# Self-attention scores from three bf16 parts of query and key, spread over the 128 rows by transfers, and a first stage in 27 slots

## The chip, the core and the metric

The kernel runs on one core of one Trainium2 chip. The metric is the device time of one execution in microseconds; several runs are given by their median. The engines are PE (TensorE, the matrix product), DVE (VectorE), ACT (ScalarE), POOL (GpSimd) and SP (SyncE, which issues the transfers).

## The reference

One decoder layer over a batch of 8 sequences of 256 rows and 256 columns, with a context of 1601 rows and 64 columns for each:

```python
x = x + self_attention(layernorm(x), wq, wk, wv, wo)        # 16 heads of 16 columns, causal
x = x + latent_cross_attention(layernorm(x), ctx, Wq, w_kc_q, w_kc_kv, W_qr, W_kr, Wo)
x = x + ffn(layernorm(x), w_gate, w_up, w_down)             # ternary weights, 8 bit activations

q, k, v = (x @ w.T for w in (wq, wk, wv))                   # each 8 x 256 x 16 heads x 16
scores = einsum('bqhd,bkhd->bhqk', q, k) / sqrt(16)
att = softmax(where(causal, scores, -inf))
out = einsum('bhqk,bkhd->bqhd', att, v).reshape(B, S, 256) @ wo.T
```

Everything is float32. The change touches how `scores` is computed, and the order of the work ahead of the first batch.

## The kernel before

**The steady part.** A batch is 4 quarters of the 16 cross-attention heads, and a quarter is 13 tiles of context rows: 52 steps, numbered 0 to 51, the same on every engine. In a step PE computes the scores of one tile into `p_sc` (lines 1545 and 1546), chunks of the row maxima of the next quarter into `p_mx` (1528), whose three banks DVE empties with a maximum each (1159), and in some steps the products of two earlier tiles with the context into `p_pv` (1555). ACT takes the exponentials into `probs` (905), POOL adds them up (652). Behind this main work every engine does side work at steps named by tables: `A_PE`, `A_ACT`, `A_DVE`, `A_POOL` give the self-attention of the next batch (`a_side`), `D_PE` and so on the output projection and the ffn of the batch before (`d_side`). Seven of the eight batches carry the self-attention of the next. All of the side work shares two PSUM banks, `p_side`; a use waits until the one before in that bank was emptied (`side_full`, `side_out`).

**The self-attention of a batch.** x1T, then kq: PE projects key and query (1406) into one bank each, and ACT copies the key to `kTs`. A head has 16 columns, that is 16 of the 128 rows. Its scores are taken as a product over all 128 rows: `qm` holds the query of each head with the other heads' rows set to zero, eight heads by ACT (`qm0` to `qm3`, line 755), eight by POOL (`mask`, line 613). The scores go in 12 groups, s0 to s11 (`scores`): of each four heads one group has the first 128 queries against 128 keys, and two groups have two heads each with the second 128 queries against 256 keys. Each head is a float32 product (1368) and a bf16 product that adds the causal mask (1369). Then come the row maximum on DVE (m, 1059), the exponentials on ACT (e, 769), the reciprocal on DVE (r, 1068), the normalisation on POOL (n, 621), transposes on PE (t, 1377), and the product with v (pv). `S_AT` gives the step of each group on PE and DVE, e follows one step later, r and n two, t three.

**SP** issues, per quarter, the transfers of the reciprocal sums (452 to 458) and the row of maxima for the next quarter (445).

**The first stage** has no main work to hide under. In it PE folds the cross-attention weights: for each of eight pairs of heads `fold` has four stages (transposes; two projections; two more; the last products), with ACT emptying each. It quantises and transposes the ffn weights (`ff_transposes`, with DVE rounding), rotates the context (`rope`, POOL), and does the self-attention of batch 0. PE and ACT follow 34 slots (`SLOTS`): a folding stage in each of the first 32, self-attention from slot 13 on, groups from slot 16. After the slots come the query projection of quarter 0, its 32 chunks of maxima, and the row of maxima. `fold_loads` are 13 transfers for a pair, into two sets of buffers.

```python
S_AT = (10, 12, 14, 16, 17, 19, 21, 22, 24, 26, 27, 29)
pe.matmul(o[:, j * w:(j + 1) * w], qm[:, h, qt * P:(qt + 1) * P], kTs[:, h // 8, 0:w], start=True, stop=False)
ins = pe.matmul(o[:, (j + 1) * w - P:(j + 1) * w], identb[:, :], causal[:, :], start=False, stop=True)
```

## Time and profile before

| | |
|---|---|
| median of 3 runs | 1683.32 us (1681.89 to 1685.53) |
| the profiled execution | 1685.9 us, its span 1684.2 us |
| PE busy | 1597.0 us, 95% |
| POOL, DVE, ACT busy | 1093.3, 971.6, 886.3 us |
| first stage, up to the first step's scores | 176.7 us |
| one batch of the steady part | 191.5 us |

The span runs from the first to the last instruction; the execution's time has 1.7 us more around it. Busy time of PE is from pipelined products whose durations overlap: two records of 0.4 us can stand 0.2 us apart. Where the cost of a product matters it is read from start to start.

### The profile page before, as it was taken

The numbers are of one execution on the slowest core, as the hardware profiler recorded it, in microseconds if no ns is written. First come the engines' busy times: TensorE is split into PE (matmuls) and PEld (weight loads), VectorE is DVE, ScalarE is ACT, GpSimd is POOL, SyncE is SP. The second block draws the span as 40 slices with busy tenths as digits, with TensorE's granted clock in tenths as the row PEclk, the third lists the DMA queues.
The fourth block names the chain that finished last, engine by engine and source line by source line (L and its number), as shares of the span: only waits on it lengthen the run. The fifth ranks groups of instructions, "written<-read, shape, count | busy, mean of one in ns | idle before, by whom it ended". The sixth has DMA issues, their size and how long they took to land.

```text
span 1684.2 us, 23878 instructions
## 1 busy us (share of the span) xinstructions
PE 1597.0 (95%) x7919; PEld 978.0 (58%) x7934; DVE 971.6 (58%) x1861; ACT 886.3 (53%) x1998; POOL 1093.3 (65%) x1000
## 2 busy tenths in 40 slices
PE   5888999999999999999999999999999999999996
PEld 3554556656665656566665656656665666556543
DVE  5214565655567565666567465665557565675645
ACT  2552456554655456555555456555556455554463
POOL 3120586668766786568766786568767686676772
PEclk9897899999999999999999999999999999999998
DMA  7320000000000000000000000000000000000000
GB/s 176 92 61 1 0 8 1 24 7 8 7 23 14 7 7 9 16 14 7 7 23 7 14 8 1 23 14 7 7 23 7 14 7 1 7 14 7 14 7 13
DMA packets 59029, 29.88 MB, mean 18 GB/s; under 512 B 39324, under 2 KB 54684, under 8 KB 58908
## 3 DMA queue, kind: packets, MB, share of 16 engines
q1 hardware_dynamic: 58908, 28.36, 6.3%
q8 instruction: 65, 1.06, 0.3%
q14 instruction: 56, 0.46, 0.1%
HBM read 25.86 MB, written 2.22 MB: 17 GB/s over the span
## 4 chain that ended last, share of the span: by engine, by line
PE 73%; issue 13%; ACT 6%; POOL 4%; DVE 2%; DMA 1%; SPq 0%; ACTq 0%; POOLq 0%
PE p_pv L1555 19%; PE p_mx L1528 10%; PE p_sc L1545 10%; PE p_sc L1546 8%; PE p_side L1368 6%; PE p_side L1469 3%; PE p_mx L1517 3%; ACT ps L769 2%; POOL acc L652 2%; PE p_side L1377 2%; PE p_side L1406 2%; PE p_side L1437 1%; ACT probs L905 1%; PE p_mx L1564 1%; PE p_side L1386 1%
## 5 line engine op out<-in xcount | busy, mean ns | idle before, releaser
L1159 DVE TENSOR_REDUCE pmax<-p_mx 128x1 f32<-128x402 f32 x1024 | 546.7, 571 | 316.8 <-PE p_mx L1528 305.0
L652 POOL TENSOR_TENSOR acc<-acc,probs 128x512 f32<-128x512 f32 x512 | 639.8, 1278 | 91.3 <-ACT probs L905 90.1
L905 ACT ACTIVATE probs<-p_sc 128x512 f32<-128x512 f32 (+1 forms) x832 | 468.9, 597 | 408.3 <-PE p_sc L1546 407.3
L1555 PE MATMUL p_pv<-probs,kv 128*64 128x512 f32 (+1 forms) x1664 | 406.4, 606 | 0.0
L1545 PE MATMUL p_sc<-Q,K 128*128 128x512 f32 (+1 forms) x832 | 372.0, 447 | 3.6 <-ACT probs L905 2.4
L1528 PE MATMUL p_mx<-K,Q 128*128 128x402 f32 x1024 | 334.5, 371 | 6.1 <-ACT sums L745 2.4
L1546 PE MATMUL p_sc<-Q,K 128*128 128x512 f32 (+1 forms) x832 | 328.8, 395 | 0.0
L1528 PEld LDWEIGHTS p_mx<-K,Q 128*128 128x128 f32 x1024 | 182.1, 190 | 173.5 <-issue 117.3
L621 POOL TENSOR_TENSOR ps<-ps,s_inv 128x512 f32<-128x512 f32 x96 | 119.7, 1247 | 133.6 <-DVE s_inv L1068 133.1
L1555 PEld LDWEIGHTS p_pv<-probs,kv 128*64 128x64 f32 (+1 forms) x1664 | 99.6, 136 | 182.8 <-issue 130.9
L1545 PEld LDWEIGHTS p_sc<-Q,K 128*128 128x128 f32 (+1 forms) x832 | 153.8, 185 | 74.2 <-ACT probs L905 23.1
L1546 PEld LDWEIGHTS p_sc<-Q,K 128*128 128x128 f32 (+1 forms) x832 | 154.5, 186 | 9.4
L1179 DVE TENSOR_TENSOR acc<-acc,probs 128x1024 f32<-128x1024 f32 (+1 forms) x95 | 135.8, 1430 | 27.5 <-ACT probs L905 14.3
L1368 PE MATMUL p_side<-kTs,qm 128*128 128x256 f32 (+1 forms) x512 | 121.9, 353 | 29.4 <-ACT ps L769 27.7
L1059 DVE TENSOR_REDUCE s_nm<-p_side 128x2 f32<-128x512 f32 (+1 forms) x96 | 66.4, 692 | 115.9 <-PE p_side L1369 115.6
L1368 PEld LDWEIGHTS p_side<-kTs,qm 128*128 128x128 f32 x512 | 78.6, 190 | 57.0 <-ACT ps L769 38.2
L769 ACT ACTIVATE ps<-p_side,s_nm 128x128 f32<-128x128 f32 (+1 forms) x256 | 103.9, 419 | 2.0 <-DVE s_nm L1059 1.8
L649 POOL TENSOR_TENSOR acc<-probs 128x512 f32<-128x512 f32 x64 | 80.3, 1275 | 25.4 <-ACT probs L905 25.4
L627 POOL CAST Q<-Q 64x1024 fp32r<-64x1024 f32 x32 | 33.0, 1030 | 97.7 <-ACT Q L745 97.7
L745 ACT ACTIVATE pT<-p_side 128x512 f32<-128x512 f32 (+2 forms) x105 | 62.7, 597 | 52.5 <-PE p_side L1377 50.3
L1151 DVE TENSOR_TENSOR Q<-p_mx,Q 64x512 fp32r<-64x512 f32 x64 | 44.1, 690 | 62.8 <-ACT Q L745 62.3
L574 POOL TENSOR_SCALAR ln_vea<-ln_mva 128x2 f32<-128x2 f32 x8 | 1.9, 231 | 105.5 <-DVE ln_mva L1043 105.5
(270 smaller groups left out, 1699.3 us busy)
## 6 DMA issues: line engine op xcount, KB each, us to landing
sums<-r_dram SPq DMA_DIRECT2D x62, 128.0 KB, 2.9
kv_in<-in_ctx_dram SPq DMA_DIRECT2D x8, 384.0 KB
x_in<-in_x_dram SPq DMA_DIRECT2D x8, 256.0 KB, 3.4
out_dram<-xn SPq DMA_DIRECT2D x7, 256.0 KB, 2.2
qm<-in_L_ffn_w_gate_dram SPq DMA_DIRECT2D x2, 512.0 KB, 4.6
probs<-in_L_xattn_Wq_dram SPq DMA_DIRECT2D x8, 128.0 KB, 2.2
probs<-in_L_xattn_Wo_dram SPq DMA_DIRECT2D x8, 128.0 KB, 2.4
ctxT<-in_L_xattn_Wq_dram SPq DMA_DIRECT2D x8, 128.0 KB, 2.2
```

The source lines that it names most:

```text
L621: pool.tensor_tensor(v, v, s_inv[:, n, 0:nh].unsqueeze(2).to_broadcast([P, nh, w]), ALU.mult).then_inc(s_norm, 1)
L649: pool.tensor_tensor(a[:, cs], probs[:, slot(b, q, 0), cs], probs[:, slot(b, q, 1), cs], ALU.add).then_inc(add_pool[s], 1)
L652: pool.tensor_tensor(a[:, cs], a[:, cs], probs[:, slot(b, q, t), cs], ALU.add).then_inc(add_pool[s], 1)
L769: ins = act.activation(ps[n % 2][:, j * w:(j + 1) * w], a_bank(f"s{n}")[:, j * w:(j + 1) * w], ACT.Exp, bias=s_nm[:, n, j:j + 1], accum_ou ...
L905: act.activation(probs[0:m, slot(b, q, t), s * QC:(s + 1) * QC], p_sc[0:m, s, :], ACT.Exp).then_inc(p_ready[s], 1)
L1159: dve.tensor_reduce(pmax[q % 2][:, c // 4, c % 4:c % 4 + 1], m_bank("mx", b, q, c)[:, 0:CH], AX.X, ALU.max).then_inc(m_out[M_BANK["mx", b, ...
L1179: dve.tensor_tensor(a[0:m, :], a[0:m, :], probs[0:m, slot(b, q, t), :], ALU.add).then_inc(add_dve, 1)
L1368: pe.matmul(o[:, j * w:(j + 1) * w], qm[:, h, qt * P:(qt + 1) * P], kTs[:, h // 8, 0:w], start=True, stop=False)
L1528: pe.matmul(m_bank("mx", b, q, c)[:, 0:CH], Q1[q % 2][:, r * P:(r + 1) * P], K1[bp][:, CH_AT[k]:CH_AT[k] + CH], start=True, stop=True).the ...
L1545: pe.matmul(p_sc[0:m, s, :], K1[bp][:, ks], Q1[q % 2][:, cs], start=True, stop=False)
L1546: pe.matmul(p_sc[0:m, s, :], K2[bp][:, ks], Q2[q % 2][:, cs], start=False, stop=True).then_inc(sc_full[s], 1)
L1555: ins = pe.matmul(p_pv[s * DC:(s + 1) * DC, :], kv[bp][0:m, t, 0:DC], probs[0:m, slot(b, q, t), s * QC:(s + 1) * QC], start=t == 0, stop=t ...
```

## The change

Key and query are each split into three bf16 parts: high (ACT's copy of the projection in bf16), middle (the rest, which DVE takes from PSUM, again in bf16 by ACT) and low (POOL). The score is the sum over eight pairs of parts, `TERMS`. The columns of the projections are put in another order (rows of a part are then column by column of the head, eight heads each), so that one transfer moves a part of all 16 heads to 16 rows: `qx` and `kx` hold in rows 16r to 16r+15 the parts of pair r. Sixteen transfers fill them (`spread`), each of 128 KB, issued by SP in step order behind the reciprocal sums of quarter 3 of the batch before. One bf16 product over 128 rows then is the head's score. `qm`, `kTs`, `qTs`, `headcol` and the masked copies go; `q_part`, `k_part`, `k_left` and `q_left` lie in buffers that are free then. v goes from step 4 to 5; s0 from step 10 to 11, s1 from 12 to 13; what follows a group follows it.

The first stage is put in 27 slots: self-attention of batch 0 starts in slot 0, its groups stand in slots 4 to 15, folding runs beside them (for pair n stage 1 in slot 3n+1, stages 0 and 2 in 3n+3, stage 3 in 3n+5), with three sets of buffers and DVE emptying stage 1 of six pairs. POOL takes over the rounding of the ffn weights (`ff_quantise`). The query projection stands in slot 21, the 32 chunks in slots 22 to 26. SP's transfers follow that order.

```diff
+TERMS = ((0, 0), (0, 1), (1, 0), (1, 1), (0, 2), (2, 0), (1, 2), (2, 1))
-S_AT = (10, 12, 14, 16, 17, 19, 21, 22, 24, 26, 27, 29)
+S_AT = (11, 13, 14, 16, 17, 19, 21, 22, 24, 26, 27, 29)
...
+            def spread(b):
+                sp.wait_ge(side_full[A_BANK["s11"]], a_at(b - 1, "s11"))
+                sp.wait_ge(side_full[D_BANK["dn1"]], d_at(b - 3, "dn1"))
+                for part, ready in ((0, kq_high), (1, kq_mid), (2, kq_low)):
+                    for n, (wide, parts) in enumerate(((kx, k_part), (qx, q_part))):
+                        sp.wait_ge(ready, at(ready, b, n + 1))
+                        for r, term in enumerate(TERMS):
+                            if term[1 - n] == part:
+                                sp.dma_start(wide[HD * r:HD * (r + 1), :, :], parts[part]).then_inc(kq_spread, 16)
...
+            def low_parts(b):
+                for n, (left, parts) in enumerate(((k_left, k_part), (q_left, q_part))):
+                    pool.wait_ge(kq_mid, at(kq_mid, b, n + 1))
+                    pool.tensor_tensor(parts[2], left, parts[1], ALU.subtract).then_inc(kq_low, 1)
...
                 if name == "kq":
+                    act.wait_ge(kq_spread, at(kq_spread, b, 0))
+                    act.wait_ge(side_full[A_BANK["op"]], a_at(b - 1, "op"))
                     act.wait_ge(side_full[A_BANK["kT"]], a_at(b, "kT"))
-                    evac(kTs[:, :, :], a_bank("kT")).then_inc(side_out[A_BANK["kT"]], 1)
+                    evac(k_part[0], a_bank("kT")).then_inc(kq_high, 1)
                     act.wait_ge(side_full[A_BANK["qT"]], a_at(b, "qT"))
-                    act.wait_ge(qm_ready, at(qm_ready, b, 0))
-                    evac(qTs[:, :], a_bank("qT")[:, S:2 * S])
+                    act.activation(q_part[0], a_bank("qT"), ACT.Copy, scale=1.0 / HD ** 0.5).then_inc(kq_high, 1)
+                if name == "parts":
+                    for proj, left, parts in (("kT", k_left, k_part), ("qT", q_left, q_part)):
+                        act.wait_ge(side_out[A_BANK[proj]], a_at(b, proj))
+                        evac(parts[1], left).then_inc(kq_mid, 1)
...
+                if name == "kq":
+                    dve.wait_ge(kq_high, at(kq_high, b, 1))
+                    dve.wait_ge(side_full[A_BANK["x1T"]], a_at(b, "x1T"))
+                    dve.tensor_tensor(k_left, a_bank("kT"), k_part[0], ALU.subtract).then_inc(side_out[A_BANK["kT"]], 1)
+                    dve.wait_ge(kq_high, at(kq_high, b, 2))
+                    dve.wait_ge(side_full[A_BANK["t10"]], a_at(b - 1, "t10"))
+                    dve.scalar_tensor_tensor(out=q_left, in0=a_bank("qT"), scalar=1.0 / HD ** 0.5, in1=q_part[0],
+                                             op0=ALU.mult, op1=ALU.subtract).then_inc(side_out[A_BANK["qT"]], 1)
...
-                    pe.matmul(o[:, j * w:(j + 1) * w], qm[:, h, qt * P:(qt + 1) * P], kTs[:, h // 8, 0:w], start=True, stop=False)
+                    u = h % 8 * KT + h // 8
+                    pe.matmul(o[:, j * w:(j + 1) * w], qx[:, u, qt * P:(qt + 1) * P], kx[:, u, 0:w], start=True, stop=False)
                     ins = pe.matmul(o[:, (j + 1) * w - P:(j + 1) * w], identb[:, :], causal[:, :], start=False, stop=True)
...
-                    if n == 6:
-                        pe.wait_ge(qm_ready, at(qm_ready, b, 1))
                     if n == 0:
-                        pe.wait_ge(side_out[A_BANK["qT"]], a_at(b, "qT"))
+                        pe.wait_ge(kq_spread, at(kq_spread, b, 256))
...
             for s in range(SLOTS):
-                if s < FOLD_STAGES * (NH // 2):
-                    fold(*divmod(s, FOLD_STAGES))
+                for name in FIRST_PE.get(s, ()):
+                    a_side(0, 0, name)
+                if s == FIRST_QUERIES:
+                    pe.wait_ge(fold_mne, 2)
+                    pe.wait_ge(ffw_te, 12)
+                    query_proj(0, 0, 0)
+                if s in FIRST_CHUNKS:
+                    pe.wait_ge(rows_set, 1)
+                    pe.wait_ge(fold_a2e, 14)
+                    for c in FIRST_CHUNKS[s]:
+                        chunk(0, 0, 0, c)
+                for hp, stage in FOLD_AT.get(s, ()):
+                    fold(hp, stage)
```

PE in a steady batch, from the end of step 10's main work to the scores of step 12. Before, group 0 (the last of its four heads is the first row) stands ahead of step 11:

```order
L1368 MATMUL p_side<-kTs,qm 128x128
L1369 MATMUL p_side<-causal,identb 128x128
L1545 MATMUL p_sc<-Q_0,K_0 128x512
L1546 MATMUL p_sc<-Q_0,K_0 128x512
L1545 MATMUL p_sc<-Q_0,K_0 128x512
L1546 MATMUL p_sc<-Q_0,K_0 128x512
L1555 MATMUL p_pv<-probs,kv 64x512 x4
L1535 MATMUL p_mx<-ident,nmax 8x128
L1545 MATMUL p_sc<-Q_0,K_0 65x512
```

Now:

```order
L1603 MATMUL p_sc<-Q_0,K_0 128x512
L1604 MATMUL p_sc<-Q_0,K_0 128x512
L1613 MATMUL p_pv<-probs,kv 64x512 x4
L1593 MATMUL p_mx<-ident,nmax 8x128
L1428 MATMUL p_side<-lent 128x128
L1429 MATMUL p_side<-causal,identb 128x128
```

The group moved behind step 11's context products and row of maxima; `lent` is the buffer that holds `qx` and `kx`.

SP in the steady part, from the reciprocal sums of a batch's last quarter to those of the next. Before:

```order
L454 DMA r_dram<-r 128x8
L458 DMA sums<-r_dram 64x512 x2
L445 DMA Q_1<-nmaxT 1x8x128
L452 DMA s<-sums 64x1x8 x2
```

Now, with the sixteen transfers between the sums and the row of maxima:

```order
L486 DMA r_dram<-r 128x8
L490 DMA sums<-r_dram 64x512 x2
L471 DMA lent<-attT 16x8x512 x6
L471 DMA lent<-k_rest 16x8x512 x3
L471 DMA lent<-attT 16x8x512 x3
L471 DMA lent<-k_rest 16x8x512 x2
L471 DMA lent<-attT 16x8x512 x2
L477 DMA Q_1<-nmaxT 1x8x128
L484 DMA s<-sums 64x1x8 x2
```

PE in the first stage, behind the transposes of the small weights. Before, folding comes first:

```order
L1615 MATMUL p_side<-ident,acc 128x128 x8
L1654 MATMUL p_sc<-ident,probs 64x128
L1657 MATMUL p_sc<-ident,probs 128x128 x4
L1663 MATMUL p_pv<-probs 128x256
L1664 MATMUL p_pv<-probs 64x256
```

Now the projections of batch 0 come first, and folding begins with stage 1:

```order
L1673 MATMUL p_side<-ident,acc 128x128 x8
L1457 MATMUL p_side<-ident,xn 128x128 x4
L1466 MATMUL p_side<-x1T,wkT 128x256 x4
L1466 MATMUL p_side<-x1T,wqT 128x256 x4
L1722 MATMUL p_pv<-probs 128x256
L1723 MATMUL p_pv<-probs 64x256
```

## Rows read from the trace of the kernel before

**Rows 1.** The page: busy time of each engine, and PE's two lines of slices.

```profile
PE 1597.0 (95%) x7919; PEld 978.0 (58%) x7934; DVE 971.6 (58%) x1861; ACT 886.3 (53%) x1998; POOL 1093.3 (65%) x1000
...
PE   5888999999999999999999999999999999999996
...
PEclk9897899999999999999999999999999999999998
```

**Rows 2.** Stretches: from:to, length, then each engine's busy us, PE's clock, DMA.

```profile
0.00:176.67 176.67, 138.97 (x656) 84.68 (x657) 64.28 (x111) 69.25 (x202) 32.93 (x51) 0.87 0.31 78
353.30:544.80 191.50, 187.13 (x951) 116.24 (x952) 117.11 (x227) 105.90 (x238) 136.93 (x123) 1.00 0.04 11
544.80:736.20 191.40, 187.05 (x949) 116.13 (x950) 117.13 (x227) 105.85 (x237) 137.01 (x123) 1.00 0.04 12
```

**Rows 3.** Waits of PE (total, times, longest): 353 to 545, 400 to 440, 440 to 480.

```profile
PE p_side L1368 <- ACT ps L769: 3.6, 4, 1.4
...
PE p_side L1368 <- ACT ps L769: 2.2, 3, 1.3
...
PE p_side L1368 <- ACT ps L769: 1.4, 1, 1.4
```

**Rows 4.** Timeline of PE, groups 0 and 1: start, us, engine, line, operation, [idle before].

```profile
396.52 0.22 PE L1369 MATMUL p_side<-causal,identb 128*128 128x128 bf16 x1
...
396.85 0.22 PE L1369 MATMUL p_side<-causal,identb 128*128 128x128 bf16 x1
...
402.52 0.70 PE L1368 MATMUL p_side<-kTs,qm 128*128 128x256 f32 x2 [0.81 <-ACT ps L769]
403.06 0.22 PE L1369 MATMUL p_side<-causal,identb 128*128 128x128 bf16 x1
...
403.60 0.22 PE L1369 MATMUL p_side<-causal,identb 128*128 128x128 bf16 x1
```

**Rows 5.** Timeline of PE: bf16 products in a row; last, line 1506 in 400 to 700.

```profile
529.88 0.62 PE L1498 MATMUL p_side<-identb,pT 128*128 128x128 bf16 x8
531.87 1.05 PE L1506 MATMUL p_side<-wdT,qm 128*128 128x256 bf16 x8
...
L1506 PE MATMUL p_side<-wdT,qm x16: 272/272/284, 531.9 to 542.6; 128*128 128x256 bf16 x16
```

**Rows 6.** Groups of the whole trace by line: busy us, mean ns | idle before.

```profile
L652 POOL TENSOR_TENSOR acc<-acc,probs 128x512 f32<-128x512 f32 x512 | 639.8, 1278 | 91.3 <-ACT probs L905 90.1
...
L613 POOL TENSOR_TENSOR qm<-qTs,headcol 128x2048 f32<-128x2048 f32 x8 | 28.8, 3602 | 18.0 <-ACT qm L755 18.0
...
L678 POOL TENSOR_SCALAR qm<-qm,f_s 128x1024 f32<-128x1024 f32 x14 | 15.7, 1124 | 11.5 <-DVE f_s L1139 11.5
...
L1093 DVE TENSOR_TENSOR x<-p_side,x 128x512 f32<-128x512 f32 x7 | 4.8, 692 | 18.1 <-PE p_side L1469 18.1
```

**Rows 7.** Transfers: KB each, us to landing; last, SP's timeline.

```profile
sums<-r_dram SPq DMA_DIRECT2D x62, 128.0 KB, 2.9
...
qm<-in_L_ffn_w_gate_dram SPq DMA_DIRECT2D x2, 512.0 KB, 4.6
probs<-in_L_xattn_Wq_dram SPq DMA_DIRECT2D x8, 128.0 KB, 2.2
...
377.59 1.10 SPq L458 DMA_DIRECT2D sums<-r_dram  x2
```

**Rows 8.** Timeline of the first stage: its start, one folding stage, the maxima, the end.

```profile
13.21 1.94 PE L1607 MATMUL p_side<-ident,ps 128*128 128x128 f32 x8 [13.21 <-DMA acc<-in_L_attn_wo_dram]
...
86.83 0.66 PE L1678 MATMUL p_sc<-probs 64*128 64x64 f32 x4
...
89.15 0.49 PE L1368 MATMUL p_side<-kTs,qm 128*128 128x128 f32 x2
...
157.44 15.56 DVE L1159 TENSOR_REDUCE pmax<-p_mx 128x1 f32<-128x402 f32 x32 [0.56 <-PE p_mx L1528]
...
176.67 0.99 PE L1545 MATMUL p_sc<-Q,K 128*128 128x512 f32 x1
```

More of the change, by code:

```diff
@@ L139 @@
 D_POOL = plan(lnf=10, xq=16, h0=43, h1=46)
[L141 to L153 removed]
+FIRST_PE = {0: ["x1T", "kq"], 2: ["v"]}
@@ new lines @@
+FIRST_ACT = {0: ["x1", "x1T", "kq"], 1: ["parts"], 2: ["v"], 4: ["e0"]}
+FIRST_DVE = {0: ["lna"], 1: ["kq"], 4: ["m0"]}
+for _n in range(GROUPS + 2):
+    for _places in (FIRST_PE, FIRST_ACT, FIRST_DVE):
+        _places.setdefault(4 + _n, [])
+    if _n >= 5 and _n % 3 == 2:
+        FIRST_PE[4 + _n].append(f"pv{(_n - 5) // 3}")
+        FIRST_ACT[4 + _n].append(f"pv{(_n - 5) // 3}")
+    if _n >= 2:
+        FIRST_PE[4 + _n].append(f"t{_n - 2}")
+        FIRST_ACT[4 + _n].append(f"t{_n - 2}")
+    if _n < GROUPS:
+        FIRST_PE[4 + _n].append(f"s{_n}")
+        FIRST_ACT[4 + _n] += [f"e{_n}"] if _n else []
+        FIRST_DVE[4 + _n] += ([f"r{_n - 1}"] if _n else []) + ([f"m{_n}"] if _n else [])
@@ new lines @@
+FIRST_DVE[16] += ["r11", "k0"]
+FIRST_DVE[17] += ["k1"]
+FIRST_DVE |= {18: ["k2"], 19: ["op", "k3"]}
+FIRST_PE[16] += ["k0"]
+FIRST_ACT[16] += ["k0"]
+FIRST_PE[17] += ["k1"]
+FIRST_ACT[17] += ["k1"]
+FIRST_PE |= {18: ["pv3", "k2"], 19: ["op", "k3"], 20: ["x2T"]}
+FIRST_ACT |= {18: ["pv3", "k2"], 19: ["x2", "k3"], 20: ["x2T"]}
+SLOTS = 27
+FOLD_SETS = 3
+FOLD_AT = {}
+for _n in range(NH // 2):
+    for _after, _stages in ((1, (1,)), (3, (0, 2)), (5, (3,))):
+        for _stage in _stages:
+            FOLD_AT.setdefault(3 * _n + _after, []).append((_n, _stage))
@@ L502, in _ @@
             fold_loads(0)
+            ff_loads(0)
+            fold_loads(1)
+            spread(0)
             for tab, src in ((cos_s, cos_t), (sin_s, sin_t)):
@@ L524, in batch @@
                         inverses(*((b, q - 1) if q else (b - 1, NQ - 1)))
+                    if q == 0 and not last(b):
+                        spread(b + 1)
                     if q == 2 and b + 2 < NB:
@@ L751, in norm_apply @@
                 ins.then_inc(ln_done[k], 1)
-            def q_heads(b, heads):
-                for h in heads:
-                    ins = act.activation(qm[:, h, :], a_bank("qT")[:, 0:S], ACT.Copy, scale=headcol[:, h:h + 1])
-                return ins
             def exps(b, n):
@@ new lines, in fold_first @@
+            def fold_first(hp):
+                for a in range(2):
+                    dve.wait_ge(fold_a1, hp * 2 + a + 1)
+                    dve.tensor_copy(f_a1[a][:, 0, :], fold_bank(hp, a)[:, 0:DM])
+                    dve.tensor_copy(f_a1[a][0:DCQ - P, 1, :], fold_bank(hp, a)[0:DCQ - P, DM:2 * DM]).then_inc(fold_a1e, 1)
+            for s in range(SLOTS):
+                for name in FIRST_DVE.get(s, ()):
+                    a_side(0, 0, name)
+                for hp, stage in FOLD_AT.get(s, ()):
+                    if stage == 1 and hp < FOLD_DVE:
+                        fold_first(hp)
+                if s == FIRST_QUERIES:
+                    q_lows(0, 0)
+                for c in FIRST_CHUNKS.get(s, ()):
+                    chunk_max(0, 0, c)
+                if s == 0:
+                    set_rows()
+                    dve.wait_ge(cst, 12)
+                for m, part in FF_DVE_AT.get(s, ()):
+                    ff_prepare(m, part)
```

294 lines of the change are left out of this document (132 added, 162 removed).

## The prediction

> **What bounds the kernel now.** I read the page's busy times first [rows 1]: PE is busy 95% of the span, POOL 65%, the others less. The slices show that PE is below nine tenths only in the first four, up to about 168 us, and that its clock falls only there. So there are two regimes. The stretches [rows 2] separate them: up to 176.7 us (the first step's scores, [rows 8]) PE is busy 139 us of 176.7 at a mean clock of 0.87, and one batch of the steady part (191.5 us, and the next 191.4) has PE busy 187.1. Of the other 4.4 us in that batch 3.6 are scores of self-attention waiting for the exponentials of the group before [rows 3]. All that is not PE work there is thus 2%, and a microsecond of PE work removed is a microsecond of the batch unless one of the other engines takes over: POOL, next, has 136.9 us of work [rows 2].
>
> **The scores, per batch.** Twelve groups of scores are PE work: four of them hold four heads of 128 keys, eight hold two heads of 256 keys. A head is now a float32 product (two records) and the bf16 causal product. From one causal product to the next it is 0.33 us for 128 keys and 0.54 us for 256 [rows 4]. Afterwards both are bf16, each with its own weight load. Rows of that form exist [rows 5]: eight products of 128 columns take 0.62 us where one lasts 0.22, so 0.057 us each; eight of 256 columns take 1.05 with one at 0.27, so 0.111 each. A head then costs 2 x 0.057 = 0.114, or 0.057 + 0.111 = 0.168. Saved: 16 x (0.33 - 0.114) = 3.5 and 16 x (0.54 - 0.168) = 6.0, together 9.4 us a batch. Seven batches carry the scores of the next one: 66 us.
>
> A stricter price for such pairs stands in the Trainium skill (TensorE: Matmul & The Clock Gate, Back-to-back issue gap): a stream of weight loads and products at 128 columns runs at some 81 ns a product. By that, estimated from the page, a head of 128 keys would cost 0.162 and 0.8 us of the 9.4 would be lost; the row with 0.057 is this kernel's own, and the measurement is used.
>
> **What the batch pays for it.** On ACT the copies of kT and qT and the eight masked copies go, four copies of 128x512 come, so it has less to do. POOL loses the 3.6 us mask at step 8 and gains two subtractions of 128x512 at step 6, 1.25 us each by its additions of that size [rows 6]. DVE gains two operations of 0.69 us (its add of 128x512 from PSUM, [rows 6]) at step 4: behind them stand the maxima of step 5. There are three banks for these, emptied before step 4 ends, so PE has room for three chunks, 1.4 us of cover; if it were gone it would cost at most 1.4 us a batch. The product for v moves from step 4 to 5, where it costs the same.
> The order of the groups changes: group 0 goes from step 10 to 11, group 1 from 12 to 13. The 0.81 us wait of group 1 [rows 4] goes, since exponentials 0 now have step 12. Group 2 stands at step 14, one step behind group 1 instead of two, and step 14 has no context products to cover it. Groups 16 to 17 and 26 to 27 are such pairs today and wait 1.3 and 1.4 us [rows 3]. I take 1.4 for the new pair, less the 0.8 and the 0.1 that is left of the 2.2 us for group 2: +0.5 us a batch. A shorter group does not lengthen the waits that stay, as they are ACT's two probs, then up to 1.5 us of exponentials, counted from the step's own scores. POOL is dense where the groups stand, and I allow 0.7 us for it. Sum: +1.2 (bounds 0 and 2.5) a batch, 8 us (0 to 18). The steady part gains 66 - 8 = **58 us** (48 to 66).
>
> **The sixteen transfers.** Nothing before moves data from SBUF to 16 rows, so they are bounded by the nearest rows [rows 7]. Issuing costs SP 0.55 us each, 9 us in all. SP reaches them after the two transfers of the reciprocal sums, which end at 378.7 in the batch that starts at 353.3; POOL's low parts are there by 381, so no wait stops SP, and the row of maxima, next in its queue, is not out before step 11 ends. Group 0 at step 11 comes at about 399.5, 20.8 us later. 128 KB lands in 2.2 us and 512 KB in 4.6, so 128 KB is 0.8 us of moving behind 1.4 of delay. Sixteen in a row are then 13 us, plus 1.4: landed at 393. The row against it is 128 KB to 64 rows at 2.9 us, 1.5 us of moving; at that rate they need 24 us and end at 404, 4.6 us late. Up to 1.2 us a transfer they cost nothing. I take 0.8 to 1.2, because that row also reads one row of DRAM 64 times.
>
> **The first stage.** Its end is the first step's scores at 176.7. I add PE's new order up. The weight transposes start at 13.2, when wo lands, as now, and with the eight small copies of the weights on ACT take until 19.8. Norm, x1T, key and query projections: to 26. High, middle and low parts with SP's issues and the landing: s0 at about 40 (the folding's first unit and v fit below). Slots 4 to 15 are PE work: four units of folding, each three stages like the one from 86.83 to 89.15 [rows 8] and 0.6 of transposes, 7.5 us = 30; ten transposes at 0.57 = 6; twelve groups at 0.4 = 5; three value products of 1.1 with 0.5 of wait = 5; two rounds of ffn transposes with waits for POOL's rounding, 4.5 each = 9; DVE's sums delaying a group, 2. That is 57, to 97. Slots 16 to 20: folding 12, transposes 1, K transposes 3, last value product 1.6, ffn round 4.5, output projection 3.5, wait for the second norm 2, x2T 0.6: 28, to 125. Slot 21: 5, to 130. Then the 32 maxima, 15.6 us on DVE [rows 8], with the last folding beside them and some 3 us of gaps: 149. Row of maxima to the scores: 3.3 us as now, 152. A mean clock of 0.87 up to there [rows 2] is 46 us at the lower of its two levels (1.2 GHz); the maxima, bound by DVE, hold half of that, and the rest costs some 10 us. The new order leaves PE fewer waits; I add 4: 156. The first stage gains **21 us**. Bounds: PE's 139 us less the 9.4 of the scores, less about 10 of half clock, behind 13 gives 133, a gain of 44, which no dependency would allow; 36 is my upper end, 8 the lower, if every step with rounding on POOL costs 2 us more.
>
> **Sum.** 58 + 21 = 79 us. The profiled execution took 1685.9 us with a span of 1684.2; minus 79 it is 1606.9. The median of the runs is 2.6 us lower, 1683.3, and 1683.3 - 79 = **1604**. Ends of this case: gains of 56 and 102, 1627 and 1581.
>
> **Rivals.**
> *The spread comes late.* Between 1.2 and 1.9 us a transfer PE waits at group 0 in seven batches: at 1.5 us 4.6 us each, 32 us, 1636. For it speaks the row with 64 rows, against it that the 128 KB pieces of a folding set, issued one behind the other, still land in 2.2 each.
> The Trainium skill (SBUF — State Buffer, Door 1: The DMA port swizzle) gives this a mechanism: bandwidth goes by how many of 16 ports the rows reach, and 16 neighbouring rows reach four. An estimate from its figures is 1.2 us a transfer, 19 us, and a landing within a microsecond of group 0. No row of this trace has such a target.
> *Slower than before.* The same place, from 1.9 us a transfer on: (20.8 - 1.4 + 79 / 7) / 16. Were the cost to grow with the falling number of rows as from 128 to 64, 16 rows would be 3.2 us, 51 us in all. At 2.2 us: 15.8 us late in seven batches, 111 us, 1683 - 79 + 111 = 1715. Against it: SBUF to SBUF needs no DRAM.
> *The first stage gains nothing*, since its chain of scores, maxima, exponentials and POOL's rounding of the ffn weights is as long as the PE order was: 1625. For it: rounding half a weight on POOL is three operations of 1.1 us [rows 6], and POOL also has the rope and the normalisations there. Against: each of these has a slot of time to spare before PE asks for it.
> *Others take over.* ACT or POOL eat half of the 58 us: 1633.
> *The change does not do what it says*: the order of the built kernel shows one bf16 product where two float32 records stood, so no chance for this.
>
> **How the numbers follow.** Forecast 0.71; spread late 0.11; slower 0.04; first stage nothing 0.06; others take over 0.05; first stage above 36 us 0.03. Range: 1578 to 1637, which leaves out the slower case, half of the late ones and tails of the forecast, under 2 in 10. A measurement of this kernel tells 0.2% (3.4 us) from no change. Faster 0.95, same 0.01, slower 0.04.
>
> **What would show it.** The batch's period: 191.4 now, 183.1 forecast. The causal products of a group 0.11 and 0.17 us apart. Idle PE in a batch: 4.4 us now, 5.6 forecast, with one of 1.4 at group 2; a line "PE waits for a DMA into lent" at group 0 would be the late spread. First step's scores at 156. If POOL is above 95% between groups 2 and 6 and PE waits for its normalised probabilities, my allowance of 0.8 was wrong. The forecast fails as a whole if PE is not the bound of the batch.

## The result: 1640.5 us, 0.9739 of before, outside the range

| | before | after |
|---|---|---|
| median | 1683.45 us | 1640.53 us (1636.97 to 1644.11, 4 runs each) |
| ratio | | 0.9739, 95% interval 0.9726 to 0.9751 |
| profiled execution, its span | 1685.9, 1684.2 us | 1644.1, 1642.3 us |
| first stage, up to the first step's scores | 176.7 us | 180.7 us |
| seven batches, from row of maxima to row of maxima | 1324.4 us | 1279.3 us |

The kernel is 43 us faster, where 79 were forecast; the end of the range was 1637. All times here and below are of undisturbed executions; the profiled execution of the first kernel with products in the waits was disturbed (2982 us) and is left out, so that no trace of that kernel stands here. In the spans, counted from row of maxima to row of maxima (SP's transfers to Q), the 41.9 us are: first stage 3.4 us longer (177.5 against 174.1), seven batches 45.1 shorter, the end 0.2 shorter.

The busy times on the page of the changed kernel, against [rows 1]:

```profile
PE 1539.2 (94%) x7663; PEld 925.1 (56%) x7678; DVE 981.4 (60%) x1883; ACT 872.3 (53%) x1932; POOL 1099.3 (67%) x1023
```

Its stretches, against [rows 2]: the first stage, then two neighbouring batches (from:to, length, busy us of PE, PE's weight loads, DVE, ACT, POOL, PE's clock, DMA):

```profile
0.00:180.70 180.70, 136.87 (x625) 80.48 (x625) 57.41 (x119) 61.60 (x178) 48.82 (x67) 0.82 0.42 88
532.50:715.80 183.30, 177.86 (x918) 108.54 (x918) 118.78 (x228) 104.82 (x231) 135.69 (x124) 1.00 0.15 24
715.80:904.40 188.60, 182.11 (x918) 110.78 (x918) 120.06 (x228) 105.06 (x231) 135.70 (x124) 0.97 0.14 23
```

PE's work in a batch fell from 187.1 to 177.9 us. From row of maxima to row of maxima, the seven periods (the first is shorter in both kernels, since it has no ffn beside it) are:

| | | | | | | | |
|---|---|---|---|---|---|---|---|
| before | 178.0 | 190.2 | 191.3 | 191.1 | 191.3 | 191.1 | 191.3 |
| after | 170.4 | 184.6 | 183.3 | 188.6 | 183.3 | 185.8 | 183.3 |
| gain | 7.6 | 5.6 | 8.0 | 2.5 | 8.0 | 5.3 | 8.0 |

Three periods are 183.3 us, where 183.1 was forecast. The second, fourth and sixth are not: they gain 2.4, 5.5 and 2.7 us less than these. In the fourth, the second of the two batches shown, the clock has a mean of 0.97. The first stage has 136.9 us of busy PE, nearly the 139.0 of before though the scores have become cheaper, at a clock of 0.82 instead of 0.87, and 4 us more of span.

PE's waits in the second of these batches (total, times, longest), against [rows 3]:

```profile
PE p_side L1428 <- ACT ps L807: 3.4, 3, 1.4
PE p_mx L1586 <- DVE Q L1200: 2.4, 1, 2.4
```

The first line is the one of before, 3.4 instead of 3.6 us. The second is new: a chunk of maxima waits for the low part of the next queries. Where it comes from shows in the timelines of the period from 347.9 us, the second in the table, DVE first, then POOL:

```profile
399.26 4.57 DVE L1228 TENSOR_TENSOR acc<-acc,probs 65x1024 f32<-65x1024 f32 x1
403.86 1.39 DVE L1200 TENSOR_TENSOR Q<-p_mx,Q 64x512 fp32r<-64x512 f32 x2
```

```profile
392.93 0.23 POOL L604 TENSOR_SCALAR ln_vef<-ln_mvf 128x2 f32<-128x2 f32 x1 [4.23 <-DVE ln_mvf L1084]
...
395.59 3.10 POOL L628 TENSOR_TENSOR kv_in<-kv_in,cos_s 128x768 f32<-128x768 f32 x2
398.65 2.12 POOL L632 TENSOR_TENSOR kv<-kv,kv_in 128x768 f32<-128x768 f32 x2
400.73 1.03 POOL L648 TENSOR_TENSOR ps<-ps,s_inv 128x512 f32<-128x512 f32 x1
401.72 1.03 POOL L654 CAST Q<-Q 64x1024 fp32r<-64x1024 f32 x1
402.71 1.99 POOL L636 COPY kv<-kv 128x768 f32<-128x768 f32 x2
```

The queries' high part is there at 401.5, but DVE is in its addition of 65x1024 until 403.8. POOL works without a gap beside it, first at the rotation's second and third piece (L628, L632), then at the normalisation of group 0 (L648). POOL has been idle for 4.23 us just before, waiting for the statistics of step 10. The same place before the change, POOL first, then DVE:

```profile
397.07 0.23 POOL L574 TENSOR_SCALAR ln_vef<-ln_mvf 128x2 f32<-128x2 f32 x1 [0.89 <-DVE ln_mvf L1043]
...
402.76 1.97 POOL L621 TENSOR_TENSOR ps<-ps,s_inv 128x512 f32<-128x512 f32 x1 [1.05 <-DVE s_inv L1068]
404.70 3.09 POOL L602 TENSOR_TENSOR kv<-kv,kv_in 128x768 f32<-128x768 f32 x2
```

```profile
404.47 1.35 DVE L1179 TENSOR_TENSOR acc<-acc,probs 65x1024 f32<-65x1024 f32 x1
```

And the first scores of step 10 on PE, before and now:

```profile
394.82 0.58 PE L1545 MATMUL p_sc<-Q,K 128*128 128x512 f32 x1
```

```profile
390.69 0.58 PE L1603 MATMUL p_sc<-Q,K 128*128 128x512 f32 x1
```

POOL goes on 2.2 us behind these scores in both kernels, so its longer wait, 4.23 instead of 0.89, has moved nothing that stands behind it. What differs is behind the wait. Group 0 now stands in step 11 instead of 10; before, its normalisation (L621) came ahead of the rotation's third piece (L602), and POOL stood 1.05 us for its reciprocal. Now it comes behind that piece, and POOL has no gap. DVE's addition also starts 8.6 us behind the scores of step 10 instead of 9.7, in the middle of POOL's work.

PE's stall is this:

```profile
405.31 0.64 PE L1586 MATMUL p_mx<-K,Q 128*128 128x402 f32 x2 [2.37 <-DVE Q L1200]
```

In the batch from 715.8 the same stall ends at 774.1, and the stretch soon after it runs at the lower clock:

```profile
780.00:785.00 5.00, 5.00 (x14) 2.57 (x11) 1.16 (x4) 2.39 (x7) 3.65 (x7) 0.50 0.01 0
```

In the three periods of 183.3 us the stall is 1.3 us, the clock stays at 1.00, and DVE's addition is one POOL operation of 1.03 us shorter:

```profile
584.79 3.54 DVE L1228 TENSOR_TENSOR acc<-acc,probs 65x1024 f32<-65x1024 f32 x1
```

So it is in all of them: the addition takes 4.57 us where the stall is 2.4 us and the clock falls (three periods), and 3.5 where it is 1.3 and the clock does not (three).

The scores themselves are as forecast. PE's timeline of groups 0 and 1 (causal products 0.11 and 0.17 us apart, against [rows 4]), then DMA as the last transfer lands:

```profile
395.52 0.22 PE L1429 MATMUL p_side<-causal,identb 128*128 128x128 bf16 x1
...
395.63 0.22 PE L1429 MATMUL p_side<-causal,identb 128*128 128x128 bf16 x1
...
401.57 0.22 PE L1429 MATMUL p_side<-causal,identb 128*128 128x128 bf16 x1
...
401.74 0.22 PE L1429 MATMUL p_side<-causal,identb 128*128 128x128 bf16 x1
```

```profile
391.00:392.00 1.00, 1.00 (x7) 0.81 (x5) 0.89 (x2) 0.38 (x1) 0.00 (x0) 1.00 0.56 49
```

The sixteen transfers, issued from 374.1 on, have landed by 392, 3.5 us ahead of group 0 at 395.5, at about 1.0 us each. The 393 of the forecast agrees only by luck: this batch starts 4.2 us earlier than the one that it was counted in. Within the batch the transfers land 3 us later than forecast, as each took 1.0 us and not 0.8, and half of the forecast slack of 6.5 us is left.

In the first stage four places of PE's timeline matter: group 0, the query projection, the first chunks, and the row of maxima:

```profile
46.62 0.29 PE L1428 MATMUL p_side<-lent 128*128 128x128 bf16 x1 [11.24 <-DMA lent<-attT]
...
135.01 2.90 PE L1575 MATMUL p_mx<-x2T,M 128*128 128x256 f32 x8
...
143.33 3.24 PE L1586 MATMUL p_mx<-K,Q 128*128 128x402 f32 x7 [2.58 <-DVE Q L1200]
...
175.63 0.38 PE L1593 MATMUL p_mx<-ident,nmax 128*8 128x128 f32 x1
```

And the four stretches of folding that stand between the chunks, with two of the chunks (second and fifth row):

```profile
146.40:150.60 4.20, 4.20 (x10) 1.39 (x8) 0.87 (x2) 0.65 (x2) 0.00 (x0) 0.51 0.00 0
150.60:153.50 2.90, 2.49 (x8) 1.22 (x7) 2.41 (x5) 0.65 (x2) 0.00 (x0) 1.00 0.00 0
153.50:157.40 3.90, 3.90 (x14) 2.11 (x13) 1.07 (x3) 0.00 (x0) 0.00 (x0) 0.56 0.00 0
...
160.70:166.10 5.40, 5.40 (x15) 2.04 (x13) 0.90 (x2) 1.13 (x3) 0.00 (x0) 0.50 0.00 0
166.10:171.50 5.40, 5.40 (x13) 3.14 (x12) 4.68 (x10) 0.38 (x1) 0.00 (x0) 0.50 0.00 0
171.50:175.60 4.10, 4.10 (x13) 2.38 (x12) 0.91 (x3) 0.00 (x0) 0.00 (x0) 0.50 0.00 0
```

All of the folding there (first, third, fourth and sixth row: 17.6 us) runs at or near the lower clock, and so do the last eleven chunks (fifth row: 0.49 us each); the second seven chunks (second row) have the full one. PE is busy all through the rows at the lower clock, so the folding is not hidden: it stands in line with the chunks.

### The profile page after: what moved, and what is told of

It reads as the page before. It is cut to its first block, busy times and chain, and to the rows that moved or that the text cites. A ratio compares the mean times of both kernels' runs of the same rounds, so it can differ in the third digit from the quotient of the medians.

```text
span 1642.3 us, 23483 instructions
## 1 busy us (share of the span) xinstructions
PE 1539.2 (94%) x7663; PEld 925.1 (56%) x7678; DVE 981.4 (60%) x1883; ACT 872.3 (53%) x1932; POOL 1099.3 (67%) x1023
## 3 DMA queue, kind: packets, MB, share of 16 engines
q8 instruction: 63, 1.03, 0.3%
## 4 chain that ended last, share of the span: by engine, by line
PE 67%; issue 15%; POOL 7%; ACT 5%; DVE 4%; DMA 1%; SPq 1%; ACTq 0%; POOLq 0%; DVEq 0%
PE p_pv L1613 18%; PE p_mx L1586 10%; PE p_sc L1603 10%; PE p_sc L1604 8%; PE p_side L1527 3%; POOL acc L679 3%; ACT ps L807 2%; PE p_side L1437 2%; PE p_mx L1575 2%; PE p_side L1466 2%; ACT probs L939 2%; PE p_side L1495 1%; PE p_side L1428 1%; PE p_mx L1622 1%; PE p_side L1446 1%
## 5 line engine op out<-in xcount | busy, mean ns | idle before, releaser
L1613 PEld LDWEIGHTS p_pv<-probs,kv 128*64 128x64 f32 (+1 forms) x1664 | 99.6, 136 | 183.1 <-issue 131.0
L648 POOL TENSOR_TENSOR ps<-ps,s_inv 128x512 f32<-128x512 f32 x96 | 114.1, 1189 | 112.0 <-DVE s_inv L1117 111.5
L1228 DVE TENSOR_TENSOR acc<-acc,probs 128x1024 f32<-128x1024 f32 (+1 forms) x95 | 148.6, 1564 | 26.1 <-ACT probs L939 14.4
L1428 PE MATMUL p_side<-lent 128*128 128x128 bf16 (+1 forms) x256 | 47.7, 253 | 35.3 <-ACT ps L807 24.0
L1575 PE MATMUL p_mx<-x2T,M 128*128 128x256 f32 x256 | 63.7, 393 | 0.4 <-ACT N L788 0.4
```

The lines of the kernel that those rows point to most:

```text
L648: pool.tensor_tensor(v, v, s_inv[:, n, 0:nh].unsqueeze(2).to_broadcast([P, nh, w]), ALU.mult).then_inc(s_norm, 1)
L1228: dve.tensor_tensor(a[0:m, :], a[0:m, :], probs[0:m, slot(b, q, t), :], ALU.add).then_inc(add_dve, 1)
L1575: ins = pe.matmul(m_bank("qp", b, q)[:, c * S:(c + 1) * S], M[:, kt, hp * P:(hp + 1) * P], x2T[bp][:, kt, :], start=kt == 0, stop=kt == KT ...
L1613: ins = pe.matmul(p_pv[s * DC:(s + 1) * DC, :], kv[bp][0:m, t, 0:DC], probs[0:m, slot(b, q, t), s * QC:(s + 1) * QC], start=t == 0, stop=t ...
```

## The experiments

All of them start from the changed kernel. Their times stand beside runs of the kernel before on the same chip, medians 1683.6 to 1684.7 us.

**Queries first.** Theory: PE waits for the low part of the queries because DVE's addition stands ahead of it.

```diff
-                if t == 0 and has_prev:
-                    add(pb_, pq, NK - 1)
                 if t == 0 and has_next:
                     q_lows(nb, nq)
+                if t == 0 and has_prev:
+                    add(pb_, pq, NK - 1)
```

> DVE takes the low part of the next queries (two operations of 0.69 us) ahead of its last addition of a quarter, at step 0 of each quarter; nothing else changes. Theory A (in the changed kernel PE waits 1.3 or 2.4 us for that low part in each steady batch, because DVE's addition of 65x1024 ahead of it, 1.35 us before, took 3.5 to 4.6 us): the wait for it is gone, every steady batch comes to some 182 us instead of 183.3 to 188.6, the clock stays at 1.00, and the kernel takes 15 to 20 us less, about 1623. Theory B (POOL's work from 395 to 405 us is the bound there, whatever DVE's order): the wait turns up at the next consumer, the total changes by less than 4 us. The first stage stays at 180.7 us in both.

Measured: 1654.4 us (1652.3 to 1672.3), ratio 0.9846 (0.9794 to 0.9897), slower than the change itself. The wait for the queries is gone from the steady batches (2.3 us are left, all in the first), but its place is taken (waits of PE over the seven batches):

```profile
PE p_side L1428 <- ACT ps L807: 40.5, 22, 5.5
PE p_mx L1586 <- DVE pmax L1208: 4.9, 6, 0.8
```

Group 2 of the scores now waits 1.8 to 1.9 us instead of 0.7, group 10 2.1, a chunk at the start of the batch 0.8; the clock falls in every batch, and the periods behind the first are 186.7 to 187.8 us. The profiled execution, 1672.3 us, is 17 us above the next of the other three, so its trace overstates this, but the fastest of the four is still 8 us above the slowest of the change. Theory A had the wait right, which went, and the time wrong. Theory B had it right that the wait turns up elsewhere, but the total is 14 us longer and not within 4. With POOL's work where it is, the order of two operations on DVE only chooses who is late.

**The rotation later.**

```diff
-ROPE_AT = {8: 0, 10: 1, 12: 2, 14: 3}
+ROPE_AT = {16: 0, 18: 1, 20: 2, 22: 3}
```

> POOL's four pieces of the rotation of the next context stand at steps 16, 18, 20 and 22 of a batch instead of 8, 10, 12 and 14. Theory A (DVE's addition is stretched by POOL's uninterrupted work beside it): the addition of 65x1024 at the start of the second quarter takes under 2.8 us, PE's wait for the low part of the queries is under 0.5 us, the steady batch comes to about 182 to 183.5 us (groups of scores late in the batch may wait for POOL instead), total 8 to 18 us less. Rival (DVE's addition is long for a reason of its own there, its data or its place): it stays at 3.5 us or more and the wait with it.

Measured: 1628.9 us (1627.5 to 1631.9), ratio 0.9673 (0.9659 to 0.9688), 11.6 below the change. DVE's timeline in a steady batch:

```profile
572.23 1.22 DVE L1228 TENSOR_TENSOR acc<-acc,probs 65x1024 f32<-65x1024 f32 x1
```

The same addition takes 1.22 us, the wait for the queries is gone from the steady batches, and the clock is 1.00 in all of them. The last five periods are 183.8 to 184.0 us: PE now waits 1.6 us a batch for POOL's normalised probabilities, where the rotation has been put. POOL's work beside DVE's addition was the cause of the long addition and of the stall. In the batches it was worth less than 11.6 us: the seven take 1271.2 us, 8.1 less than with the change, and the rest of the difference lies in the first stage, where the two kernels have the same instructions (see the end).

**The rotation earlier**, ahead of POOL's wait for the statistics of step 10.

```diff
-ROPE_AT = {8: 0, 10: 1, 12: 2, 14: 3}
+ROPE_AT = {3: 0, 5: 1, 7: 2, 9: 3}
```

> POOL's four pieces of the rotation stand at steps 3, 5, 7 and 9 of a batch instead of 8, 10, 12 and 14, all of them ahead of the statistics of step 10, for which POOL waits 4.2 us in the changed kernel. Theory A (the second and third piece, held behind that wait, run at 395.6 to 402.8 us, beside DVE's addition and the low part of the queries): the addition takes 1.2 to 2.7 us, PE's wait for the queries is gone, no later wait for POOL comes in its place, and the steady batch is 182 to 183 us, 8 to 14 us less in all. Rival (any time at which POOL does this work costs the same): some 1629 to 1640, with a wait of PE for POOL or DVE elsewhere in the batch.

Measured: 1620.0 us (1619.4 to 1627.1), ratio 0.9631 (0.9611 to 0.9651), 20.5 below the change. One batch of it:

```profile
522.90:704.70 181.80, 177.48 (x917) 108.54 (x918) 116.00 (x228) 104.72 (x231) 134.76 (x124) 1.00 0.15 24
```

The periods behind the first are 180.9 to 182.0 us, with 4.3 us of idle PE. Seven batches take 1259.4 us, 65.0 less than before the change and 19.9 less than with it, where 8 to 14 were expected. POOL's work is the same; only the idle time in which it is done is another.

**Chunks behind the folding**, in the first stage.

```diff
-SLOTS = 27
+SLOTS = 28
-FIRST_CHUNKS = {22 + n: range(7 * n, min(7 * n + 7, NPC)) for n in range(5)}
+FIRST_CHUNKS = {27: range(NPC)}
```

> In the first stage the 32 chunks of maxima stand in one slot behind all of the folding, instead of seven to a slot between its last units. Theory A (interleaved, the folding runs with PE's clock at 0.5 and stands in line with the chunks: 17.6 us of folding and 14.7 of chunks): the folding behind the query projection runs ahead of the chunks, covers the 2.6 us that PE waits for the queries and takes 9 us at the full clock, then the chunks take 15.6; the first step's scores come at 168 to 171 instead of 180.7, the total is 10 to 12 us less. Rival (PE's work simply adds up and the clock falls in any order): 177 to 181, total within 4 us.

Measured: 1633.8 us (1628.2 to 1641.6), ratio 0.9703 (0.9672 to 0.9734); the first step's scores at 170.2. PE's timeline from the first folding stage behind the query projection to the row of maxima:

```profile
136.42 0.27 PE L1710 MATMUL p_sc<-ident,probs 128*64 128x128 f32 x1
...
150.79 0.81 PE L1586 MATMUL p_mx<-K,Q 128*128 128x402 f32 x3
151.91 14.24 PE L1586 MATMUL p_mx<-K,Q 128*128 128x402 f32 x29 [0.31 <-DVE pmax L1208]
167.22 0.38 PE L1593 MATMUL p_mx<-ident,nmax 128*8 128x128 f32 x1 [1.07 <-DVE nmax L1216]
```

14.4 us of folding at the full clock, of which 3 stood ahead of the chunks in the change too, then 16.4 of chunks, where the change took 37.7 from the end of the query projection to the row of maxima; here it is 30.6. From 156 us to the row of maxima the clock is 0.51: it falls among chunks alone too, at DVE's pace and with no wait of PE over 0.3 us since the folding. Theory A holds for the place; in the total 6.7 us are left, where 10 to 12 were expected, with runs 13 us apart.

**Folding in the wait.** The second pair's folding goes ahead of group 0.

```diff
-for _n in range(NH // 2):
+FOLD_AT = {1: [(0, 1)], 3: [(0, 0), (0, 2), (1, 1), (0, 3), (1, 0), (1, 2)], 5: [(1, 3)]}
+for _n in range(2, NH // 2):
...
-            FOLD_AT.setdefault(3 * _n + _after, []).append((_n, _stage))
+            FOLD_AT.setdefault(3 * (_n - 1) + _after, []).append((_n, _stage))
...
             spread(0)
+            fold_loads(2)
...
```

> In the first stage the folding of the second pair stands ahead of the first group of scores, each later pair three slots sooner, the third set of weights is loaded ahead of the tables, and the last pair uses a bank of the maxima instead of one of p_side. Theory A (the 11.2 us that PE waits for the sixteen transfers are idle time and the folding fits in): the first group still starts at 46 to 48, the wait falls to 3 or 4 us, and the first step's scores come 7 to 12 us sooner, since one unit of 7.5 us has left the part behind and more of the folding is done before the clock falls. Rival (a later unit then waits for its weights, or DVE and ACT are late with their part of the groups): under 3 us.

Measured: 1648.4 us (1645.9 to 1652.5), ratio 0.9795 (0.9778 to 0.9811), slower than the change. Two of PE's waits in the first stage:

```profile
46.74 0.29 PE L1429 MATMUL p_side<-lent 128*128 128x128 bf16 x1 [3.31 <-DMA lent<-attT]
...
106.30 1.22 PE L1723 MATMUL p_pv<-ctxT 128*128 128x256 f32 x2 [13.04 <-DMA x<-in_L_xattn_W_kr_dram]
```

The wait ahead of group 0 fell as expected, but the sixth pair's weights are queued on SP behind those of w_down, which wait for POOL's rounding until 93.4 us, and PE stands 13.0 us for them. The first step's scores come at 182.7, 2 us later and not 7 to 12 sooner. The rival decided: a later unit waited for its weights.

**Half of the transfers**, in batch 0. This kernel leaves the small terms out of the scores of batch 0.

```diff
-                            if term[1 - n] == part:
+                            if term[1 - n] == part and (b or r < 4):
...
```

> Of the sixteen transfers of batch 0 only the eight of the first four pairs are sent, so the scores of batch 0 lack the small terms; all other batches are whole. Theory A (the wait at the first group of scores in the first stage is the rate at which the transfers land, 1.0 us each): the first group starts at 38 to 40 us instead of 46.6, and PE's wait there falls from 11.2 to 3 to 5 us. Rival (the wait is the fixed delay of a landing or the chain of the three parts): less than 3 us sooner. What the rest of the first stage makes of it: 3 to 8 us less if PE's order is the bound behind it, none if weights or POOL's rounding are.

Measured: 1631.2 us, one execution. Group 0 starts at 38.0 us, 8.6 sooner for eight transfers:

```profile
37.96 0.22 PE L1432 MATMUL p_side<-lent 128*128 128x128 bf16 x1 [3.72 <-issue]
```

So the wait is the rate, 1.0 to 1.1 us a transfer. The first step's scores come at 171.2, 9.5 sooner, where 3 to 8 were expected. In the stretches compared behind group 0 PE has the same work at the same clock as in the change, 9.4 or 9.5 us sooner (0.57 from 58.5 to 66.5 us instead of from 68 to 76): what stands behind group 0 moves with it, as it would if PE's order is the bound there.

**All of it**: folding in the wait, chunks behind the folding, and the loads of the fifth pair put ahead of those of w_up, of the sixth and seventh ahead of those of w_down; once with the rotation later and once earlier.

```diff
...
+            fold_loads(3)
+            fold_loads(4)
+            ff_loads(1)
+            fold_loads(5)
+            fold_loads(6)
+            ff_loads(2)
+            fold_loads(7)
...
+FIRST_CHUNKS = {25: range(NPC)}
```

> Rotation at steps 16 to 22, the second pair folded ahead of the first group of scores, the loads of the fifth and sixth pair ahead of those of w_up and w_down (in the run before the sixth pair waited 13.0 us for its weights behind w_down), and the 32 chunks behind all folding. If the parts add up: steady batches of 183.9 us and the first step's scores at 158 to 164 us, total 1614 to 1622. Rival (the gains of the first stage overlap, or a late load takes one of them back): 168 to 172, total 1624 to 1630.

> As the run before with the rotation at steps 3, 5, 7 and 9. By theory A of the rotation's place it is 4 to 10 us below the one with steps 16 to 22; by the rival within 3 us of it or above.

Measured: 1625.2 us (1622.8 to 1627.7), ratio 0.9649 (0.9633 to 0.9665), and 1610.2 us (1607.3 to 1617.4), ratio 0.9569 (0.9545 to 0.9594). The second is the best of the kernels that compute the whole layer, 30 us below the change. The first lies where its rival had it (first step's scores at 170.4, 168 to 172 expected); the second is 15 us below the first, where 4 to 10 were expected. Their first stages, up to the transfer of the row of maxima:

```profile
0.00:167.80 167.80, 130.03 (x618) 77.14 (x619) 57.45 (x119) 61.81 (x178) 48.81 (x67) 0.85 0.45 95
```

```profile
0.00:159.60 159.60, 123.62 (x618) 73.33 (x619) 57.30 (x119) 61.56 (x178) 48.82 (x67) 0.90 0.47 100
```

The two kernels have the same instructions there, since the rotation of batch 0 has its own order; yet 8.2 us lie between them, with 6.4 us more of busy PE and a lower clock in the first. The second's first stage is where the first was expected. The rotation's place is worth the rest: the seven batches take 1271.0 and 1259.6 us, 11.5 us apart.

**Products in the waits.** 17 products that nothing reads are put into the wait ahead of group 0; then also 4 in each of two later waits (not in the diff).

```diff
+            def filler(n):
+                for _ in range(n):
+                    pe.matmul(p_mx[:, 1, :], ident[:, :], x1T[:, :, :].rearrange("p k s -> p (k s)"), start=True, stop=True)
...
+                if s == 4:
+                    filler(17)
...
```

> The changed kernel with 17 float32 products of 128x512 that nothing reads, ahead of the first group of scores, where PE waits 11.2 us for the transfers: some 9.9 us of work put into that wait, and nothing else. Theory A (the clock falls to 0.5 because PE had stood idle there, and the work behind it pays): the clock stays at 1.00 from 35 to 60 us instead of 0.62 and 0.82, the part from the first group to 60 us gets 2 to 3 us shorter, the wait is 1 to 2 us, and the first step's scores come 2 to 8 us sooner than the 180.7 of the changed kernel. Rival (the clock falls for what PE does later, not for the wait): no difference in the clock behind the first group, first stage within 2 us or longer by what the products overrun.

> As the run before, and 4 such products in each of the two waits of 2.9 and 2.6 us (second norm, queries) ahead of the chunks. Theory A (in the changed kernel the clock is at 0.5 from 130 to 137 us and from 143 us to the end of the first stage because of those two waits, so the 17.6 us of folding between the chunks run at half speed): the clock stays near 1.00 up to the first chunks, the folding between them takes 9 to 13 us, and the first step's scores come at 164 to 172 us. Rival (the chunks, which PE could do in half the time that DVE needs, take the clock down by themselves): the folding there still takes over 15 us, first stage within 3 us of the run before.

Measured: 1641.6 us for the first (1640.5 to 1642.4), no different from the change, so nothing of the 2 to 8 us that were expected shows in the total. 1635.3 us for the second (1634.2 to 1640.7), ratio 0.9706 (0.969 to 0.9723), 5 below the change. Its stretches, of PE alone (length, busy us, clock, DMA):

```profile
35.00:46.60 11.60, 11.60 (x28) 1.00 1.18 118
46.60:60.00 13.40, 13.35 (x66) 1.00 0.82 166
...
68.00:76.00 8.00, 5.79 (x45) 0.57 0.58 160
...
140.00:150.00 10.00, 9.18 (x30) 1.00 0.00 0
150.00:160.00 10.00, 10.00 (x28) 0.53 0.00 0
```

The 17 products took 14.7 us and not 9.9, so they overran the wait, and group 0 starts at 50.1 instead of 46.6. Where the waits are filled the clock is 1.00, from 35 to 68 us and from 76 to 150, where the change had 0.62 and 0.82 around group 0 and 0.51 from 130 to 137 and 0.55 from 143 to 150. In between it falls, in the change as here (0.57 from 68 to 76), at a wait of 3.0 us for POOL's rounding that no product fills. Then, among chunks and folding, it falls to 0.5 though PE has had no wait over 0.5 us since 120 us, and stays there; the folding between the chunks still takes 15.2 us, and the first step's scores come at 176.4. So both have a part: with the waits filled the clock stays up, as theory A has it, and among the chunks it falls without such a wait, as the rival has it, and the rival decides the part from the chunks on. The gain of 5 us in the total is within what such a first stage varies by (see the end).

This trace shows one more thing. From 141.2 to 146.7 us, all at the full clock, seven chunks and a folding stage take 5.5 us, of which the maxima on DVE are 3.5. PE gets three banks ahead of DVE and no further, and the folding stage (2.3 us) is longer than that lead. So seven chunks in a row and then folding hide only part of the folding at the full clock too.

**Groups spaced**, on the best kernel. In this one the transposes of group 3 are copied over those of group 0 before the value product of the first four heads reads them.

```diff
-S_AT = (11, 13, 14, 16, 17, 19, 21, 22, 24, 26, 27, 29)
+S_AT = (11, 13, 15, 16, 18, 20, 22, 23, 24, 26, 28, 29)
```

> The kernel of the eighth run with groups of scores at steps 11, 13, 15, 16, 18, 20, 22, 23, 24, 26, 28, 29: of the pairs one step apart (14, 17, 22, 27 ended them before) only the one that ends at 23 stands in a step without context products. Theory A (the 3.5 us that PE waits in a batch for exponentials come only where the second group of a pair has no context products ahead of it, at steps 14, 17 and 27, as steps 22 and 24 show no wait): 1 to 2 us of waits are left, the steady batch is 179.5 to 181 us instead of 181.8, total 5 to 15 us less, about 1600. Rival (ACT, DVE or POOL are late with three groups in a row, 22, 23 and 24): waits of the same sum elsewhere, within 4 us.

Measured: 1606.8 us (1605.1 to 1614.2), ratio 0.9548 (0.9523 to 0.9573); periods 181.4 to 181.5 instead of 181.8. PE's waits over the seven batches:

```profile
PE p_side L1431 <- ACT ps L810: 13.4, 14, 1.5
PE p_side L1449 <- ACT pT L791: 10.9, 7, 1.6
```

The waits for exponentials fell from 24.9 to 13.4 us, and 10.9 came back as waits for ACT's copy of the transposes, which now stand in the step of the value product. The rival was right that the sum stays (within 4 us in the total: 3.4), though not for the reason it gave, three groups in a row.

## Why the prediction missed

In the spans 37 us of the forecast gain are missing: 24 in the first stage, 13 in the seven batches.

- **PE as the bound of the batch, and the price of a score**: right. PE's work fell by 9.2 us a batch against 9.4; the causal products are 0.11 and 0.17 us apart.
- **What the batch pays**: 1.2 us were allowed (0 to 2.5). The period of 183.3 is 7.8 to 8.0 us below its neighbours of before, with 8.2 forecast, but by other rows, so the agreement is luck: group 2 waits 0.7 instead of 1.4, and a wait for the queries that the sum does not have adds 1.3. In three periods of seven that wait is 2.4 us and the clock falls after it, which takes 2.4 to 5.5 us of their gain. The step that failed is the one on the order of the groups. It prices the move of group 0 from step 10 to 11 by the exponentials that PE waits for, and puts POOL at a flat 0.7 us (0.8 where it lists the signs). It does not ask what the move does to POOL and DVE: POOL's gap of 1.05 us between the pieces of the rotation goes, and DVE's addition falls into unbroken POOL work and takes 3.5 to 4.6 us instead of 1.35. Seven batches gained 45.1 us instead of 58. With the rotation ahead of POOL's wait they gain 65.0. That POOL's work beside the addition is the cause is shown by both runs that move the rotation; that the move of group 0 brought them together is read from the two timelines, and no run puts group 0 back at step 10. That POOL lost its 3.6 us mask at step 8 lengthened its wait from 0.9 to 4.2 us and, as POOL resumes at the same point, did no harm; it made the room that the earlier rotation uses.
- **The transfers**: in the steady part 1.0 us each, in the range of 0.8 to 1.2 that was taken, and early enough. An estimate from the Trainium skill (SBUF — State Buffer, Door 1: The DMA port swizzle) was 1.2 us each, and a landing within a microsecond of group 0; the trace has 1.0 and 3.5 us to spare, and the trace decides. At 128 KB in 1.0 us, some 130 GB/s, they run far below the 315 GB/s at which weights land in this trace from 20 to 25 us. In the rival that was not reached, growth as from 128 to 64 rows (0.8 to 1.5) would give 16 rows more than 5 us, not 3.2.
- **Group 0 of the first stage at 40 us**: 46.6. Behind projections that end at 26, 40 leaves 14 us, which is sixteen transfers at their lowest price, 0.8 us, and the landing, and nothing else. The projections ended at 28, and the transfers took 1.1 us each there.
- **From group 0 to the end of the query projection, 90 us**: 91, but the parts cancel: 61, 28 and 3 us where 57, 28 and 5 were added up.
- **The 32 maxima, 15.6 us on DVE with the last folding beside them**: this is the step that failed most, 38 us instead of 19. It took the folding at its price at the full clock and as hidden under DVE. The prediction itself gave the maxima half of the 46 us at the lower clock, but did not ask what a chunk costs PE there: 0.49 us, as long as on DVE. PE then has no room beside it, and the folding took 17.6 us in line. [rows 8] show 32 chunks at DVE's pace; that PE was all but full beside them, at the lower clock, could be read from the same trace:

```profile
160.00:173.00 13.00, 12.31 (x26) 7.19 (x25) 13.00 (x27) 0.00 (x0) 0.00 (x0) 0.50 0.00 0
```

- **The ranges**: a first stage that loses was given no chance, and the two misses were priced as rivals one at a time. A first stage without gain (1625, here 3 us worse still) and 13 us of the steady gain missed together give 1640.

## To carry to other kernels

When work is moved by a step, follow the engines that are not the bound too: which of their waits go, what then stands in their queues without a gap, and whose instruction meets whose. A wait that only grows longer moves nothing behind it, but it is room into which work can be put. In a stage bound by another engine, ask what PE's part costs at the clock that the stage has: at the lower one the chunks left PE no idle time here. Work put between them was not hidden; put ahead of them it ran at the full clock. Price a stage that is all dependencies with a loss in its range.

## What was not expected of the hardware

- DVE's addition of two SBUF operands (65x1024) took 4.57 us beside POOL's unbroken work and 1.22 us without. It started while a POOL instruction ran, three more followed without a gap, and it ended 1.08 us after the last of these (402.75). POOL's copies that ran then took 1.99 us, with 1.00 in the kernel with the rotation earlier. In the periods of 183.3 us it ended 1.08 us after the second of these three, and the third, POOL's cast, took 2.03 us instead of 1.03. So each holds up the other, and DVE was held through several instructions. The Trainium skill (SBUF — State Buffer, Who interferes with whom, and Summary: rules for kernel authors) says that a DVE instruction with two SBUF inputs contends with a GpSimd one that reads SBUF, and that the second to issue blocks until the first has finished. The trace agrees on the pair; the block lasted over the running instruction and two or three more.
- The same instructions of the first stage took 180.7, 181.3, 171.3 and 175.8 us up to the first step's scores (the change, queries first, rotation later, rotation earlier), and 170.4 and 162.2 in the last pair. The clock's mean goes with it (0.82 in the change, 0.87 with the rotation later). What makes the clock fall in other places under the same instructions is not shown, so a stage of waits has a spread of some 10 us that no sum of durations gives, and a gain of an experiment in it can be luck by as much: what the chunks behind the folding gave is shown by its timeline, not by its total.
